# When probabilities are loaded back, and how the combine is cut, in a strided attention over images

## The chip, the cores and the metric

The kernel runs on one core of one Trainium2 chip. The metric is the device time of one execution in microseconds (us), the median of several runs.

## The reference

The input x has the shape (2, 256, 256, 256): two images, 256 by 256 pixels, 256 channels, f32. The layer is a residual one: x + conv(group_norm(x)). The conv is an outlook attention of kernel 3, stride 2, with 8 heads of 32 channels:

```python
x = x + _L0_conv_ref(_gn(x), ...)                 # _gn: 32 groups over H, W and 8 channels
# in _L0_conv_ref, B=2, h=w=128, kk=9, heads=8, hd=32
pooled = xb.reshape(B, C, h, s, w, s).mean(axis=(3, 5))        # 2x2 means
a = (pooled @ attn_w.T + attn_b) * scale, softmax over the last 9 of (8, 9, 9)
v = jnp.einsum('blpi,poi->blpo', unfold(x), Wp)                # 9 taps, 256x256 weights each
o = jnp.einsum('bnlpq,bnlqd->bnlpd', a, v)                     # 9x9 mix per position and head
y = fold(o)                                                    # overlap-add onto 256x256
y = y @ proj_w.T + proj_b
```

(Cut and partly put into words; "unfold" and "fold" are the 3x3 patches with stride 2 and their overlap-add.)

## The kernel before

A first phase computes the group statistics of both images. Then come 256 units t (NT), one for each of 128 column pairs (J) of two images. The 128 positions of a unit lie on the partitions. All engines run the same step function in a loop over t, each with its own order of work, and each step handles several units at different stages; semaphores join the engines. The stages of one unit are:

- SP loads two columns of x (`load_x`, L268); POOL subtracts the mean, ACT and DVE split x into a high and a low part (`x_hi`, `x_lo`).
- PE makes the v products in five groups (`v_group` 0 to 4, L424), ACT scales them into `vtok` (`v_out`, L561 to L567).
- SP and ACT copy v by DMA into another layout, `vg`, five DMAs each (`move_v`, L231). The wait at its head is for all nine evacuations of the unit.
- PE transposes the pooled slab (`transpose_slab`, L486) and makes the logits (`logits`, L450); DVE and ACT do the softmax in two pieces (`softmax_in`, `exp`, `softmax_out`, L674 to L701) in the tile `tl`.
- SP stores the probabilities to a scratch in DRAM (`store_probs`, L275; one DMA of 128 by 648 f32, counted by s_as in 16s), and loads them back in another layout, `ag`, with 14 small DMAs (`load_probs`, L286, counted by s_ag).
- PE combines v and probabilities in four parts (`combine` 0 to 3, L466) of 3, 3, 2 and 2 groups; part s writes bank s % 2 of `psc`, and waits until DVE has evacuated the part before the last (`y_out`, L716 and L717, counted by s_ye).
- PE projects in two halves (`project`, L477), DVE adds to the residual (`res_add`, L725), POOL loads the residual's tile, adds the bias and stores the result.

In step t, PE combines unit t, projects unit t-1, makes v of unit t+2 and the logits of unit t+3. DVE runs `softmax_out(t+3)` last in its step. SP's step t stands in this order: `move_v(t+1)`, `load_probs(t+1)`, `store_probs(t+2)`, `load_x(t+5)`; a DMA queue's waits hold up all that stands behind them. The ring of `ag` has two places, that of the scratch three. PE's order in step t is combine 0, v group 0, transposes, combine 1, first half of the projection, v group 1, combine 2, logits, combine 3, v group 2, second half of the projection, v groups 3 and 4.

`load_probs(t)` waits until the store of its own unit has landed: `wait(sp, s_as, lin(t, 16, 16))`, where lin(t, k, m) is k * t + m. The combine's first part waits for the landing of both `vg` and `ag`.

Of the kernel before, what the change touches and what calls it, by code (L numbers as in the profile page):

```python
# [15 lines left out]
NT = B * J  # L16
# [36 lines left out]
def lin(t, k, m=0):  # L53

    return k * t + m if isinstance(t, int) else (BODY * k) * t.i + (k * t.c + m)
# [7 lines left out]
def ring(t, n):  # L63
    return (t if isinstance(t, int) else t.c) % n
# [6 lines left out]
def present(t):  # L71
    return (not isinstance(t, int)) or 0 <= t < NT
# [27 lines left out]
def build(nc, x, conv_wt, attn_wt, attn_b, proj_wt, proj_b, avg_m, ident_m, out):  # L100
    with ExitStack() as ctx:
# [6 lines left out]
        def sem(name):  # L108
            return ctx.enter_context(nc.semaphore(name))
# [81 lines left out]
        s_l = sem("s_logits")  # L191
        s_sm = sem("s_softmax_steps")
        s_exp = sem("s_exp")
        s_as = sem("s_probs_stored")
        s_ag = [sem("s_ag0"), sem("s_ag1")]
        s_c = sem("s_combined")
# [7 lines left out]
        def wait(eng, s, v):  # L204
            if isinstance(v, int) and v <= 0:
                return
            eng.wait_ge(s, v)
# [27 lines left out]
        @block.sync  # L235
        def _(sp):
            sp.dma_start(avgm, avg_m).then_inc(s_w, 16)
            sp.dma_start(wvt, conv_wt.rearrange("(a p) i j o -> p a i j o", p=P)).then_inc(s_w2, 16)

            def stat_tiles(i):  # L240
                for k in range(2):
                    if not (isinstance(i, int) and i == 0):
                        sp.wait_ge(s_bn, 2 * i - 1 + k)
                    n = i % (W // STAT_W)
                    src = x.rearrange("b (a h) w c -> (b a) h (w c)", a=2)[
                        bass.ds((i // (W // STAT_W)) * 2 + k, 1), :, bass.ds(n * STAT_W * C, STAT_W * C)]
                    sp.dma_start(xt[k], src.rearrange("o h f -> (o h) f").rearrange(
                        "h (w c) -> h w c", c=C)).then_inc(s_xt[k], 16)

            stat_tiles(0)  # L250
            sp.dma_start(wa[:], attn_wt.rearrange("(a p) f -> p a f", p=P)).then_inc(s_w, 16)
            sp.dma_start(wp[:], proj_wt.rearrange("(a p) o -> p a o", p=P)).then_inc(s_w, 16)
            sp.dma_start(ab[:], attn_b.partition_broadcast(P)).then_inc(s_w, 16)
            sp.dma_start(pb[:], proj_b.partition_broadcast(P)).then_inc(s_w, 16)
            sp.dma_start(ident[:], ident_m).then_inc(s_w, 16)
            with sp.Fori(1, B * STAT_TILES // 2) as i:
                stat_tiles(i)

            sp.wait_ge(s_st, STAT_DONE)
            sp.dma_start(sstat[:, 0:1], mean_c[0:1]).then_inc(s_std, 16)  # L260
            sp.dma_start(sstat[:, 1:2], rstd_c[0:1]).then_inc(s_std, 16)

            def load_x(t):
                k = ring(t, 2)
                wait(sp, s_lo, lin(t, 1, -1))
                for a in range(2):
                    src = x_rows[bass.ds(lin(t, 2), 2), a * P:(a + 1) * P, :].rearrange("h w c -> w h c")
                    sp.dma_start(xraw[:, k, a], src).then_inc(s_xl[k], 16)  # L268

            def store_probs(t):  # L270

                k = ring(t, 2)
                wait(sp, s_sm, lin(t, SM, SM))
                dst = bass.AP(scr.tensor, ring(t, 3) * SCR + NA, [[NA, P], [1, NA]])
                sp.dma_start(dst, tl[:, k]).then_inc(s_as, 16)  # L275

            def load_probs(t):

                k = ring(t, 2)
                wait(sp, s_as, lin(t, 16, 16))  # L280
                for n in range(GT + 1):
                    lo, hi = max(0, 2 * n - 2), min(GR, 2 * n + 1)
                    at = ring(t, 3) * SCR + n * NA + (lo - (2 * n - 2)) * PF
                    src = bass.AP(scr.tensor, at, [[NF, Q], [GT * NA, NG], [1, (hi - lo) * PF]])
                    dst = ag[Q * n:Q * (n + 1), k, :, lo:hi].rearrange("p g r f -> p g (r f)")
                    sp.dma_start(dst, src).then_inc(s_ag[k], 16)  # L286

            load_x(0)
            load_x(1)
            sp.wait_ge(s_std, 32)  # L290
            with nc.allow_non_contiguous_dma(reason="a few statistics"):
                for b in range(B):
                    for k in range(2):
                        sp.dma_start(cstat[:, b, k, :],
                                     sstat[b, k, 1:C + 1].rearrange("(a c) -> c a", a=2)).then_inc(s_stl, 16)
                    src = bass.AP(sstat.tensor, (2 * b + 1) * (C + 1), [[2, P], [1, 3]])
                    sp.dma_start(vscale[:, b], src).then_inc(s_stl, 16)
            sp.wait_ge(s_zero, ZEROED)
            for k in range(3):
                sp.dma_start(scr[k].rearrange("(p f) -> p f", p=P),  # L300
                             agvg[:, 2 * NG * C:2 * NG * C + SCR // P]).then_inc(s_scr, 16)
            sp.wait_ge(s_scr, 48)

            def step(t):
                if present(t + 1):
                    move_v(sp, t + 1, 0, NG // 2)
                if present(t + 1):
                    load_probs(t + 1)
                if present(t + 2):
                    store_probs(t + 2)  # L310
                if present(t + 5) and not (isinstance(t, int) and t + 5 < 2):
                    load_x(t + 5)

            run(sp, step)

        @block.gpsimd
# [91 lines left out]
        def _(pe):  # L408
# [35 lines left out]
            def logits(t):  # L444
                k = ring(t, 2)
                wait(pe, s_pu, lin(t, 1, 1))
                wait(pe, s_sm, lin(t, SM, 1 - SM))
                for n in range(2):
                    for a in range(2):
                        last = nc.tensor.matmul(psl[:, n, 0:NA // 2], pooled[:, k, a],  # L450
                                                wa[:, a, n * (NA // 2):(n + 1) * (NA // 2)],
                                                start=(a == 0), stop=(a == 1))
                last.then_inc(s_l, 1)
# [17 lines left out]
            def project(t, h):  # L471
                k = ring(t, 2)
                wait(pe, s_ye, lin(t, 4, 4))
                wait(pe, s_ra, lin(t, 2, h))
                for n in range(2):
                    for a in range(2):
                        last = nc.tensor.matmul(psp[:, n], y3[:, k, a, n, 1 + h * P:1 + (h + 1) * P], wp[:, a],  # L477
                                                start=(a == 0), stop=(a == 1))
                last.then_inc(s_pj, 1)
# [13 lines left out]
            def step(t):  # L493
                here, ahead = present(t), present(t + 2)
                if here:
                    combine(t, 0)
                if ahead:
                    v_group(t + 2, 0)
                if present(t + 4):
                    transpose_slab(t + 4)  # L500
                if here:
                    combine(t, 1)
                if present(t + -1):
                    project(t + -1, 0)
                if ahead:
                    v_group(t + 2, 1)
                if here:
                    combine(t, 2)
                if present(t + 3):
                    logits(t + 3)  # L510
                if here:
                    combine(t, 3)
                if ahead:
                    v_group(t + 2, 2)
                if present(t + -1):
                    project(t + -1, 1)
                if ahead:
                    v_group(t + 2, 3)
                    v_group(t + 2, 4)
# [89 lines left out]
        def _(dve):  # L609
# [119 lines left out]
            def step(t):  # L729
                here, behind = present(t), present(t + -1)  # L730
                if here:
                    y_out(t, 0)
                if present(t + 3):
                    x_lo(t + 3)
                if here:
                    y_out(t, 1)
                if behind:
                    res_add(t + -1, 0)
                if here:
                    y_out(t, 2)  # L740
                if present(t + 3):
                    softmax_in(t + 3)
                if here:
                    y_out(t, 3)
                if behind:
                    res_add(t + -1, 1)
                if present(t + 3):
                    softmax_out(t + 3)
# [28 lines left out]
```

## Time and profile before

| | us |
|---|---|
| median of 3 runs | 5069.82 |
| runs | 5066.87 to 5079.14 |
| the profiled execution, its own time | 5096.31 |
| its span, first to last instruction | 5094.5 |

The profile is of one execution, on one core. Times in its rows are counted from the span's start. PE is TensorE, with its weight loads apart as PEld; DVE is VectorE, ACT ScalarE, POOL GpSimd, SP SyncE. SPq, ACTq and POOLq mark instructions that only issue a DMA. An idle time of an engine stands in brackets, with what ended it. PEclk, or clock, is the granted share of TensorE's full clock.

### The profile page before, as it was taken

How to read it: one execution, taken by the hardware profiler on the slowest of the kernel's cores; microseconds unless marked ns; L12 is line 12 of the kernel's file. 1: busy time of each engine (PE TensorE's matmuls, PEld its weight loads, DVE VectorE, ACT ScalarE, POOL GpSimd, SP SyncE). 2: the span in 40 equal slices, each digit the busy share in tenths (PEclk: the TensorE clock that was granted, in tenths of full speed). 3: DMA queues.
4: the chain of work that ended last, by engine and by line, in shares of the span. 5: the costliest groups of instructions: out<-in, count | busy, mean ns of one | idle time of the engine just before them, and what ended most of it. 6: DMA issues, size and time to landing. Idle time of an engine off the chain costs nothing.

```text
span 5094.5 us, 150314 instructions
## 1 busy us (share of the span) xinstructions
PE 4476.4 (88%) x56848; PEld 3590.9 (70%) x56848; DVE 3567.5 (70%) x6996; ACT 1570.7 (31%) x3334; POOL 2187.8 (43%) x1807
## 2 busy tenths in 40 slices
PE   0003999999999999999999999999999999999998
PEld 0002777777777777777777777777777777777776
DVE  7887666666666766666766767667667666776774
ACT  0001333333333333333333333333333333333332
POOL 0002444444444444444444544444444444444443
PEclk9999999999999999999999999999999999999999
DMA  9784777787778877777778877778778777877785
GB/s 360 308 351 161 224 224 226 226 229 228 226 221 228 230 223 221 228 219 228 228 226 230 232 225 226 227 224 229 223 218 229 223 230 228 231 229 225 225 228 166
DMA packets 1000694, 1179.74 MB, mean 232 GB/s; under 512 B 416580, under 2 KB 863944, under 8 KB 995784
## 3 DMA queue, kind: packets, MB, share of 16 engines
q1 hardware_dynamic: 715400, 607.59, 39.8%
q0 software_dynamic: 110656, 402.70, 24.3%
q10 hardware_dynamic: 174080, 160.50, 13.8%
q8 instruction: 534, 8.75, 0.7%
q14 instruction: 24, 0.20, 0.0%
HBM read 627.02 MB, written 220.18 MB: 166 GB/s over the span
## 4 chain that ended last, share of the span: by engine, by line
PE 59%; SPq 21%; DMA 10%; issue 5%; DVE 4%; ACT 1%; DVEq 0%; POOL 0%; ACTq 0%
PE psv L424 23%; PE psc L466 15%; PE psp L477 12%; SPq L286 11%; SPq L231 10%; PE psl L450 8%; DMA agvg<-scr_probs 6%; DMA agvg<-in_x 4%; DVE res L616 2%; ACT vtok L567 1%; PE psx L486 1%; DVE slab L616 1%; DVE slab L623 1%; DVE agvg L652 0%; DVEq L616 0%
## 5 line engine op out<-in xcount | busy, mean ns | idle before, releaser
L466 PE MATMUL psc<-agvg 126*32 126x78 f32 x40960 | 1204.0, 251 | 122.9 <-DMA agvg<-scr_probs 83.9
L466 PEld LDWEIGHTS psc<-agvg 126*32 126x32 f32 x40960 | 962.3, 112 | 416.5 <-issue 375.4
L367 POOL TENSOR_TENSOR res<-res,pb 128x1024 f32<-128x1024 f32 (+1 forms) x256 | 640.4, 2502 | 1331.7 <-DVE res L725 1315.8
L424 PE MATMUL psv<-wvh,xl 128*128 128x256 f32 (+1 forms) x3072 | 1189.9, 387 | 7.9 <-ACT vtok L561 5.6
L424 PE MATMUL psv<-wvl,xh 128*128 128x256 f32 (+1 forms) x3072 | 1038.9, 338 | 18.1 <-issue 18.1
L424 PE MATMUL psv<-wvh,xh 128*128 128x256 f32 (+1 forms) x3072 | 1037.1, 338 | 0.0
L477 PE MATMUL psp<-wp,y 128*128 128x256 f32 x4096 | 996.7, 386 | 2.1 <-DVE res L725 2.1
L565 ACT ACTIVATE vtok<-psv,vscale 128x256 f32<-128x256 f32 x768 | 363.8, 474 | 1692.1 <-PE psv L424 1692.1
L477 PEld LDWEIGHTS psp<-wp,y 128*128 128x128 f32 x4096 | 757.9, 190 | 148.6 <-issue 45.0
L561 ACT ACTIVATE vtok<-psv,vscale 128x256 f32<-128x256 f32 x768 | 338.8, 475 | 1325.6 <-issue 1083.0
L424 PEld LDWEIGHTS psv<-wvh,xl 128*128 128x128 f32 x3072 | 579.5, 189 | 152.3 <-issue 87.2
L725 DVE TENSOR_TENSOR res<-psp,res 128x512 f32<-128x512 f32 (+1 forms) x512 | 353.7, 691 | 465.7 <-PE psp L477 463.1
L424 PEld LDWEIGHTS psv<-wvh,xh 128*128 128x128 f32 x3072 | 579.6, 189 | 89.2 <-issue 19.8
L360 POOL DMA_DIRECT2D res<-in_x x254 | 183.5, 723 | 1045.5 <-DMA out_y<-res 1015.3
L450 PE MATMUL psl<-wa,pooled 128*128 128x324 f32 x2048 | 628.0, 450 | 0.0
L424 PEld LDWEIGHTS psv<-wvl,xh 128*128 128x128 f32 x3072 | 581.1, 189 | 58.5
L693 DVE TENSOR_TENSOR quart<-half 128x144 f32<-128x144 f32 x256 | 601.6, 2350 | 8.8
L716 DVE TENSOR_TENSOR y<-psc,y 128x156 f32<-128x156 f32 x1016 | 294.8, 290 | 401.3 <-PE psc L466 393.8
L674 DVE TENSOR_TENSOR tl<-psl,ab 128x648 f32<-128x648 f32 x256 | 213.2, 833 | 475.5 <-PE psl L450 475.5
L334 POOL TENSOR_TENSOR xraw<-xraw,gmean 128x1024 f32<-128x1024 f32 x256 | 508.8, 1988 | 36.6 <-DMA xraw<-in_x 31.2
L450 PEld LDWEIGHTS psl<-wa,pooled 128*128 128x128 f32 x2048 | 369.1, 190 | 169.4 <-issue 42.9
L717 DVE COPY y<-psc 128x312 f32<-128x312 f32 (+1 forms) x1024 | 429.0, 419 | 10.0 <-PE psc L466 10.0
(70 smaller groups left out, 3973.8 us busy)
## 6 DMA issues: line engine op xcount, KB each, us to landing
agvg<-in_x SPq DMA_DIRECT2D x32, 4096.0 KB, 12.7
slab<-in_x POOLq DMA_DIRECT2D x256, 512.0 KB, 5.6
xraw<-in_x SPq DMA_DIRECT2D x512, 256.0 KB
res<-in_x POOLq DMA_DIRECT2D x254, 512.0 KB, 7.1
out_y<-res POOLq DMA_DIRECT2D x254, 512.0 KB
agvg<-vtok ACTq DMA_DIRECT2D x1024, 126.0 KB
agvg<-vtok SPq DMA_DIRECT2D x1024, 126.0 KB
scr_probs<-tl SPq DMA_DIRECT2D x256, 324.0 KB, 3.4
```

What stands on the lines that cost most here:

```text
L231: eng.dma_start(vg[at:at + Q * (hi - lo), k, g], src).then_inc(s_vg[k], 16)
L286: sp.dma_start(dst, src).then_inc(s_ag[k], 16)
L334: nc.gpsimd.tensor_tensor(cols, cols, mean, ALU.subtract).then_inc(s_xm, 1)
L367: nc.gpsimd.tensor_tensor(tile, tile, pb[:].unsqueeze(1).unsqueeze(1).broadcast_to([P, 2, n, C]), ALU.add).then_inc(s_rb, 1)
L424: last = nc.tensor.matmul(psv[:, bank, at * C:(at + n) * C], x_part[:, k, 2 * a + row, first:first + P], w_part[:, a, ki, kj].rearrange("p ...
L450: last = nc.tensor.matmul(psl[:, n, 0:NA // 2], pooled[:, k, a], wa[:, a, n * (NA // 2):(n + 1) * (NA // 2)], start=(a == 0), stop=(a == 1))
L466: last = nc.tensor.matmul(psc[part, s % 2, n // 4, 3 * GR * (g - g0):3 * GR * (g - g0 + 1)], vg[0:KP, k, g, n * HD:(n + 1) * HD], probs[:, n],
L477: last = nc.tensor.matmul(psp[:, n], y3[:, k, a, n, 1 + h * P:1 + (h + 1) * P], wp[:, a], start=(a == 0), stop=(a == 1))
L565: nc.scalar.activation(vtok[:, k, 3 * ki + 2], psv[:, bank, 0:C], ACT.Copy, scale=vscale[:, b, ki:ki + 1]).then_inc(s_vev, 1)
L693: nc.vector.tensor_tensor(quart[:], half[:, 0:2], half[:, 2:4], ALU.add).then_inc(s_sm, 1)
L717: nc.vector.tensor_copy(y3[:, k, :, 1:3, rows], y[:, :, 1:3]).then_inc(s_ye, 1)
L725: nc.vector.tensor_tensor(tile, psp[:, 2 - n:], tile, ALU.add).then_inc(s_ra, 1)
```

## The change

`load_probs` moves to the end of SP's step and one unit further ahead: step t loads unit t+2 instead of t+1. It no longer waits for the store of its unit, but for the logits of the unit after it (s_l at t+2+2 = t+4, that is `logits(t+3)`); the last unit, which has no such successor, waits for all stores and for the combine of the unit before. `logits(t)` gets a wait of its own: s_as at 16 t, the landing of the stores of all units before t. On PE, combine 0 and 1 stand together at the step's head, combine 2 and 3 together behind the first half of the projection; the logits follow them, and v groups 1 and 2 come behind the logits. DVE's `y_out` is paired in the same way.

```diff
             def load_probs(t):
                 k = ring(t, 2)
-                wait(sp, s_as, lin(t, 16, 16))
+                if isinstance(t, int) and t == NT - 1:
+                    wait(sp, s_as, 16 * NT)
+                    wait(sp, s_c, 4 * (t - 1))
+                else:
+                    wait(sp, s_l, lin(t, 1, 2))
...
             def step(t):                        # SP
                 if present(t + 1):
                     move_v(sp, t + 1, 0, NG // 2)
-                if present(t + 1):
-                    load_probs(t + 1)
                 if present(t + 2):
                     store_probs(t + 2)
                 if present(t + 5) and not (isinstance(t, int) and t + 5 < 2):
                     load_x(t + 5)
+                if present(t + 2):
+                    load_probs(t + 2)
...
             def logits(t):                      # PE
                 wait(pe, s_pu, lin(t, 1, 1))
                 wait(pe, s_sm, lin(t, SM, 1 - SM))
+                wait(pe, s_as, lin(t, 16))
...
                 if here:                        # PE, step
                     combine(t, 0)
+                    combine(t, 1)
                 if ahead:
                     v_group(t + 2, 0)
                 if present(t + 4):
                     transpose_slab(t + 4)
-                if here:
-                    combine(t, 1)
                 if present(t + -1):
                     project(t + -1, 0)
+                if here:
+                    combine(t, 2)
+                    combine(t, 3)
+                if present(t + 3):
+                    logits(t + 3)
                 if ahead:
                     v_group(t + 2, 1)
-                if here:
-                    combine(t, 2)
-                if present(t + 3):
-                    logits(t + 3)
-                if here:
-                    combine(t, 3)
-                if ahead:
                     v_group(t + 2, 2)
...
                 if here:                        # DVE, step
                     y_out(t, 0)
+                    y_out(t, 1)
                 if present(t + 3):
                     x_lo(t + 3)
-                if here:
-                    y_out(t, 1)
                 if behind:
                     res_add(t + -1, 0)
                 if here:
                     y_out(t, 2)
+                    y_out(t, 3)
                 if present(t + 3):
                     softmax_in(t + 3)
-                if here:
-                    y_out(t, 3)
                 if behind:
                     res_add(t + -1, 1)
```

## Rows read from the trace of the kernel before

**Rows 1.** Span and mean granted clock of the core.

```profile
core 0: 5094.5 us, clock 0.996
```

**Rows 2.** One window over the steps: busy time by engine, clock, DMA share, GB/s.

```profile
480.00:5050.00 4570.00, 4431.19 (x56410) 3555.38 (x56412) 3147.48 (x5839) 1552.19 (x3308) 2150.24 (x1768) 1.00 0.79 225
```

**Rows 3.** Waits, whole span: total us, times, longest.

```profile
PE psc L466 <- DMA agvg<-scr_probs: 83.9, 108, 5.2
```

**Rows 4.** Timeline of PE, one step: start, us, line, operation, count, idle before.

```profile
1028.76 1.37 PE L466 MATMUL psc<-agvg 126*32 126x78 f32 x48
1030.06 0.39 PE L424 MATMUL psv<-wvh,xl 128*128 128x256 f32 x1
...
1031.90 1.37 PE L466 MATMUL psc<-agvg 126*32 126x78 f32 x48
1033.20 1.99 PE L477 MATMUL psp<-wp,y 128*128 128x256 f32 x8
1034.84 0.47 PE L424 MATMUL psv<-wvh,xl 128*128 128x256 f32 x1
...
1035.83 0.97 PE L466 MATMUL psc<-agvg 126*32 126x78 f32 x32
1036.73 2.45 PE L450 MATMUL psl<-wa,pooled 128*128 128x324 f32 x8
1039.11 0.97 PE L466 MATMUL psc<-agvg 126*32 126x78 f32 x32
1040.01 0.50 PE L424 MATMUL psv<-wvh,xl 128*128 128x512 f32 x1
...
1041.52 1.89 PE L477 MATMUL psp<-wp,y 128*128 128x256 f32 x8
1043.05 0.58 PE L424 MATMUL psv<-wvh,xl 128*128 128x512 f32 x1
...
1046.64 1.37 PE L466 MATMUL psc<-agvg 126*32 126x78 f32 x48 [0.47 <-DMA agvg<-scr_probs]
```

**Rows 5.** Timeline of SP's queue, from step to step.

```profile
1012.38 6.46 SPq L231 DMA_DIRECT2D agvg<-vtok  x5
1018.96 6.22 SPq L286 DMA_DIRECT2D agvg<-scr_probs  x14
...
1029.73 5.95 SPq L231 DMA_DIRECT2D agvg<-vtok  x5
1035.79 6.87 SPq L286 DMA_DIRECT2D agvg<-scr_probs  x14
...
1119.72 0.89 SPq L231 DMA_DIRECT2D agvg<-vtok  x1
```

**Rows 6.** Chain of waits in order of time, 1028 to 1066: start, us, what.

```profile
1060.70 4.15 DMA agvg<-scr_probs
```

**Rows 7.** Timeline of DVE, the last operation of the softmax in this step.

```profile
1030.78 0.83 DVE L701 TENSOR_TENSOR tl<-tl,one 128x648 f32<-128x648 f32 x1
```

**Rows 8.** By source line, L275 (the store of probabilities), its landing.

```profile
DMA to landing us min/median/max: 2.2/3.5/5.7
```

**Rows 9.** Timeline of POOL, the issue of the residual's load in this step.

```profile
1034.82 0.72 POOL L360 DMA_DIRECT2D res<-in_x  x1 [4.74 <-DMA out_y<-res]
```

**Rows 10.** By source line, L360 (the residual's load), its landing.

```profile
DMA to landing us min/median/max: 3.9/7.1/9.0
```

**Rows 11.** A window at the lower granted clock (third figure from the end).

```profile
3636.66:3640.07 3.41, 3.41 (x26) 0.50 0.79 185
```

**Rows 12.** Timeline of PE around this window.

```profile
3635.24 1.36 PE L466 MATMUL psc<-agvg 126*32 126x78 f32 x48 [1.90 <-DMA agvg<-scr_probs]
3636.53 0.48 PE L424 MATMUL psv<-wvh,xl 128*128 128x256 f32 x1
...
3639.71 1.45 PE L466 MATMUL psc<-agvg 126*32 126x78 f32 x48
```

**Rows 13.** By source line, L231: issue of one DMA, ns min/median/max.

```profile
L231 SPq DMA_DIRECT2D agvg<-vtok x1280: 799/976/3076, 477.0 to 5053.7; - x183
```

## The prediction

> **What bounds the kernel now.** I read the core's span and clock first [rows 1], then one window over all steps, without the statistics phase ahead of them: PE is busy for 4431 of 4570 us, 97%, and the DMA engines for 0.79 at 225 GB/s [rows 2]. Then the waits, for what PE lacks when it does stand: the one large entry inside the steps is the combine, which waits for the probabilities' loads 108 times, for 83.9 us in all [rows 3]. Then the timeline of PE over one step, from combine to combine [rows 4]; I call the start of a step's first combine T, here 1028.76. The four parts of the combine take 1.30, 1.30, 0.90 and 0.90 us, group 0 of v with the slab's transposes 1.84, the first half of the projection 1.64, group 1 0.99, the logits 2.38, group 2 1.51, the second half of the projection 1.53, groups 3 and 4 3.12 (1043.05 to 1046.17, where the wait of 0.47 begins). The sum is 17.4 us: PE without a wait. The timeline of SP gives what a step really takes: from 1012.38 to 1119.72 it begins six steps, 17.89 each [rows 5]. So only about 0.5 us of a step is not PE's own work, and the chain of waits, cut to two steps, says where it comes from: between combine and combine it goes through SP's issues of `move_v` (L231) and `load_probs` (L286), and from the last load's issue 4.15 us go until it has landed [rows 6]. SP's queue is the second bound, close behind PE: 0.97 from T to the first `move_v`, some 13 of issue, 4 of landing make over 18. That is what the change touches.
>
> **The change, part by part.** *The loads.* `load_probs` goes from the place right behind `move_v` to the end of SP's step, for one unit further ahead. Its 14 DMAs are the same, and in their new place they have more than a step until their combine. So the wait of [rows 3] should go: a gain of up to 83.9 us.
>
> *The store and the load of x.* They move ahead of `load_probs` and past its 14 issues, so the store of unit t+2 is issued right behind `move_v`'s five DMAs. `move_v` begins 0.97 behind T (1029.73 against 1028.76), and from its first issue to the next DMA SP needs 6.58 and 6.06 us in the two steps shown, 6.3 on the mean [rows 4, 5]. The store so goes out at T + 7.3. Its data is ready by then: the last step of the softmax ends at 1031.61, T + 2.9 [rows 7]; in both orders it follows the second half of the projection, which ends 3.1 us ahead of the step's end, so it stays near T + 2.9, hidden behind `move_v`; it would cost only from T + 7.3 on.
>
> *The new wait on PE.* `logits(t+3)` waits until s_as has reached 16(t+3), which counts the stores of units 0 to t+2, and the last of these is the store just named, issued in the same step. In the new order PE comes to the logits after combine 0 and 1, group 0, transposes, projection, combine 2 and 3: 1.30 + 1.30 + 1.84 + 1.64 + 0.90 + 0.90 = 7.9 us behind T [rows 4]. The store has barely been issued then. Everything behind the logits on PE (groups 1 to 4, a projection) waits too, and with group 4 the evacuation on which SP's next `move_v` waits. That closes a loop: evacuation, `move_v`, store, its landing, logits, the rest of PE's step, evacuation.
>
> *How long the store takes to land.* Today it takes 2.2 at least, 3.5 in the median and 5.7 at most [rows 8], but behind the small loads of the probabilities. In its new place five copies of up to 126 KB stand ahead of it on SP's queue and five more run on ACT's. The nearest row for a large transfer begun at that moment of the step is the load of the residual, issued 6.1 us behind T, which takes 7.1 in the median [rows 9, 10]. I take the middle between 3.5 and 7.1, 5.3, and keep both (and 2.2) as ends. The DMA rate bears the middle out: `move_v`'s 1.25 MB on both queues, the 0.5 MB of the output's store, which is on its way until shortly before the residual's load [rows 9], and the store's own 0.33 MB take 9.2 us at the 225 GB/s of the steps [rows 2]; counted from one shortest landing, 2.2, behind `move_v`'s start, that ends at T + 12.4, 5.1 behind the store's issue. On the order within a queue the Trainium skill, "DMA: Bandwidth & Descriptors", section "Queues, rings and completion order", says that each DMA engine takes a ring's descriptors in the order in which they were put there. By that rule the 3.5 of today is too short for the new place; by the 3.5 the step below would be 21.6 and not 23.4.
>
> *The loop, added up.* 0.97 to `move_v`, 6.3 of issue, 5.3 of landing: the logits start at T + 12.6, a stall of 4.7 us. Then logits 2.38, group 1 0.99, group 2 1.51, projection 1.53, groups 3 and 4 3.12. The sum is 22.1 us a step against 17.89.
>
> *The clock.* A stall of this length may lower PE's clock. After a wait of 1.90 us in front of the combine at 3635.24, the granted clock was 0.50 (1.2 of 2.4 GHz) from 3636.66 to 3640.07, and group 0 with the transposes took 3.18 us there, 1.34 more than at full clock [rows 4, 11, 12]. The new stall is over twice as long and comes in every step; the work right behind it, logits and groups, lies on the loop. I put 1.3 a step on it, with nothing as the lower end and 1.7 (half of such a stretch) as the upper: 23.4 us. The Trainium skill, "TensorE: Matmul & The Clock Gate", section "HAM oscillation — how this bites in real kernels", tells of a kernel that waits for a DMA in every tile and so starts each tile at the lower clock. This is a rule that speaks against the change; by it the step is 23.4, and without it 22.1.
>
> *The load's new wait on SP.* `load_probs(t+2)` waits for the same logits and holds up what follows on SP, `move_v` of the next step. Its 14 issues take 6.22 and 6.87 us [rows 5]; the next evacuation comes 7.15 + 0.97 = 8.1 behind the logits. I cost it at nothing: PE's groups hide it. If the issues took over 8.1 us, the excess would be added to each step.
>
> *Combine and `y_out` in two blocks.* The banks are two, so combine 0 and 1 need only the last unit's evacuations, and combine 2 starts at T + 6.1, when DVE, free from T + 2.9 on, has run `y_out` 0 and 1. DVE is not on the loop. Fewer changes between kinds of matmul may save some tenths ahead of the stall, which the stall takes back: nothing.
>
> **The rivals.** *The store lands as early as today* (3.5). For it speaks that half of today's stores do [rows 8], with SP's queue not empty ahead of them either; against it, that what stands ahead now is 1 KB rows by the hundred, with ACT's beside them. Step 21.6 with the clock's loss, 3.7 more than now, times 254 steps 940: about 6010. Without the clock's loss 20.3: 5680.
>
> *The clock holds.* For it: PE waited over 100 times in front of a combine [rows 3], up to 5.2 us, and the mean clock of the whole span is still 0.996 [rows 1]. Against it: those waits are 0.8 us long on the mean, the new one 4.7. 22.1, 4.2 more, times 254: about 6140.
>
> *No stall: faster.* The store would have to be down by T + 7.9. With the shortest landing of 2.2, `move_v`'s five issues must take under 4.7 us. The shortest single issue is 0.80 [rows 13], five of them 4.0, so it is not excluded; against it, the two steps shown took over 6, and the median issue is 0.98. Then the probabilities' wait is gone and PE's 17.4 is the step: 0.49 less, times 254, 124 us: 4945. From a sum of issue and landing of 6.9 us on, the stall decides.
>
> *Worse.* The landing is that of the residual's load, 7.1, and the clock costs 1.3 to 1.7: 25.2 to 25.6, 6920 to 7030.
>
> **How the numbers follow.** The profiled execution took 5096 us (span 5094.5 [rows 1], the rest lies around it), 26 above the median of the runs, 5070. 23.4 less 17.89 is 5.5; with 254 steps that have all their parts, 1400 us more: 6496 by the profiled execution, 6470 by the median. Chances: this case 0.5; landing as today with the clock's loss 0.18, without it 0.04; the clock holds 0.12; worse 0.1; no stall 0.04, and a stall as large as the gain 0.02. The range goes from 5680 (3.5 and no loss of clock) to 6950 (7.1 with 1.3). Under 0.3% (15 us) a measurement of this kernel cannot tell from no change; faster 0.04, same 0.02, slower 0.94.
>
> **What the changed profile would show.** The waits of the combine for the probabilities' loads gone; in their place an idle time of 3 to 6 us of PE in front of the logits (L450's successor), in nearly every step, ended by the DMA of the store. SP's `move_v` beginning every 22 to 24 us. A mean granted clock of about 0.93. Landing of the store around 5 us. The prediction is wrong if `move_v` is issued in under 5 us or the store lands in under 3, if the clock stays at 1.0 (then 6140), or if SP comes to `move_v` late because `load_probs` is not yet issued.

## The result and the profile after

The changed kernel takes 6929.02 us in the median (6916.34 to 6929.44, 4 runs) against 5074.48 of the kernel before, measured beside it: ratio 1.3639, 95% interval 1.3591 to 1.3686. The forecast was 6470 with a range of 5680 to 6950, so the time lies inside, near the upper end, and 460 us above the likeliest value. (One of the six runs of version e7 below took 5125.34 us at a clock of 0.909, against 0.988 to 0.992 in the other five, and is left out of its time and ratio.)

First the window over the steps of the kernel after, to be held against [rows 2], and the mean clock, against [rows 1].

```profile
480.00:6870.00 6390.00, 4808.58 (x56312) 3874.79 (x56312) 3158.65 (x5836) 1601.04 (x3305) 2149.39 (x1765) 0.86 0.56 161
```

```profile
core 0: 6926.8 us, clock 0.872
```

PE is busy for 75% of the window instead of 97%, at a lower clock; the DMA engines went from 0.79 to 0.56. No engine is near a bound, so something waits. The list of waits (total in us, times, longest) says what.

```profile
PE psl L455 <- DMA scr_probs<-tl: 1529.4, 255, 13.0
```

The combine's wait for the probabilities [rows 3] is gone, and PE waits in front of the logits (L455, L450 before) for the store of the probabilities, 255 times, 6.0 us each in the mean. The timeline of PE over one step of the kernel after, from combine to combine (most matmuls of the v groups and the transposes left out):

```profile
2012.73 2.54 PE L471 MATMUL psc<-agvg 126*32 126x78 f32 x96
2015.21 0.39 PE L428 MATMUL psv<-wvh,xl 128*128 128x256 f32 x1
...
2016.96 1.89 PE L482 MATMUL psp<-wp,y 128*128 128x256 f32 x8
2018.78 1.78 PE L471 MATMUL psc<-agvg 126*32 126x78 f32 x64
2027.94 4.68 PE L455 MATMUL psl<-wa,pooled 128*128 128x324 f32 x8 [7.38 <-DMA scr_probs<-tl]
2031.95 0.89 PE L428 MATMUL psv<-wvh,xl 128*128 128x256 f32 x1
...
2034.72 1.89 PE L482 MATMUL psp<-wp,y 128*128 128x256 f32 x8
2036.26 0.58 PE L428 MATMUL psv<-wvh,xl 128*128 128x512 f32 x1
...
2039.31 2.58 PE L471 MATMUL psc<-agvg 126*32 126x78 f32 x96
```

Up to the logits the step is as in [rows 4], a little shorter. Then 7.38 us of nothing, and 4.01 us from the start of the logits to the next matmul (2027.94 to 2031.95) instead of 2.38. This step, 26.6 us, is longer than the mean one below. The same step on SP's queue shows what PE waits for:

```profile
2013.70 6.18 SPq L231 DMA_DIRECT2D agvg<-vtok  x5
2020.00 0.93 SPq L275 DMA_DIRECT2D scr_probs<-tl  x1
2021.22 2.83 SPq L268 DMA_DIRECT2D xraw<-in_x  x2
2032.66 5.14 SPq L290 DMA_DIRECT2D agvg<-scr_probs  x14
2040.28 5.85 SPq L231 DMA_DIRECT2D agvg<-vtok  x5
```

With T = 2012.73, `move_v` begins at T + 0.97 and the store goes out at T + 7.27, both as forecast. The chain of waits, in order of time, has the landing in one piece:

```profile
2020.00 7.90 DMA scr_probs<-tl
2027.90 0.04 issue
2027.94 4.68 PE psl L455 x8
```

By source line, the landing of all the stores, against [rows 8], and the logits' matmuls (duration in ns min/median/max, then first and last start):

```profile
DMA to landing us min/median/max: 3.0/6.7/9.3
```

```profile
L455 PE MATMUL psl<-wa,pooled x2048: 436/747/910, 453.5 to 6857.5; 128*128 128x324 f32 x187
```

The store takes 6.7 us in the median instead of 3.5 (7.9 in the step shown). The first of the logits' matmuls starts at 453.5 and the last at 6857.5, for 256 units, so a step is (6857.5 - 453.5) / 255 = 25.1 us, 7.2 more than before. One window inside the stall and one over the logits that follow it:

```profile
2025.00:2028.00 3.00, 0.06 (x1) 0.06 (x1) 0.00 (x0) 0.00 (x0) 0.00 (x0) 0.50 0.91 335
2028.00:2031.95 3.95, 3.95 (x8) 2.53 (x9) 0.00 (x0) 0.00 (x0) 0.00 (x0) 0.50 0.17 67
```

Read two things here. The granted clock is 0.50, the lower of the two levels, in the stall and through all of the logits. And the DMA engines are 0.91 busy at 335 GB/s while PE waits, and 0.17 when it works again: the stall falls into a burst of transfers, of which the store is only one.

### The profile page after: what moved, and what is told of

It is laid out like the page before. It is cut to its first block, busy times and chain, and to the rows that moved or that the text cites. A ratio compares the mean times of both kernels' runs of the same rounds, so it can differ in the third digit from the quotient of the medians.

```text
span 6926.8 us, 150315 instructions
## 1 busy us (share of the span) xinstructions
PE 4859.7 (70%) x56848; PEld 3914.6 (57%) x56848; DVE 3577.6 (52%) x6996; ACT 1620.6 (23%) x3334; POOL 2190.5 (32%) x1807
## 3 DMA queue, kind: packets, MB, share of 16 engines
q0 software_dynamic: 110656, 402.70, 17.4%
## 4 chain that ended last, share of the span: by engine, by line
PE 41%; DMA 27%; SPq 23%; issue 3%; DVE 3%; ACT 2%; DVEq 0%; ACTq 0%; POOL 0%
DMA scr_probs<-tl 24%; SPq L231 23%; PE psv L428 19%; PE psl L455 16%; PE psp L482 6%; DMA agvg<-in_x 3%; ACT vtok L569 2%; DVE res L618 1%; DVE slab L618 1%; DVE slab L625 0%; DVE agvg L654 0%; DVEq L618 0%; SPq L207 0%; ACT vtok L567 0%; ACTq L207 0%
## 5 line engine op out<-in xcount | busy, mean ns | idle before, releaser
L455 PE MATMUL psl<-wa,pooled 128*128 128x324 f32 x2048 | 1114.0, 720 | 1529.4 <-DMA scr_probs<-tl 1529.4
L455 PEld LDWEIGHTS psl<-wa,pooled 128*128 128x128 f32 x2048 | 624.4, 320 | 1891.4 <-DMA scr_probs<-tl 1477.5
L428 PE MATMUL psv<-wvh,xl 128*128 128x256 f32 (+1 forms) x3072 | 1231.4, 401 | 0.0
L471 PE MATMUL psc<-agvg 126*32 126x78 f32 x40960 | 1116.3, 252 | 69.5 <-issue 63.1
L471 PEld LDWEIGHTS psc<-agvg 126*32 126x32 f32 x40960 | 986.5, 112 | 257.3 <-issue 250.5
L428 PE MATMUL psv<-wvl,xh 128*128 128x256 f32 (+1 forms) x3072 | 1058.9, 345 | 0.0
L428 PE MATMUL psv<-wvh,xh 128*128 128x256 f32 (+1 forms) x3072 | 1055.5, 344 | 0.0
L482 PE MATMUL psp<-wp,y 128*128 128x256 f32 x4096 | 969.7, 380 | 2.1 <-DVE res L727 2.1
L428 PEld LDWEIGHTS psv<-wvh,xl 128*128 128x128 f32 x3072 | 617.1, 201 | 133.7 <-issue 72.5
L428 PEld LDWEIGHTS psv<-wvl,xh 128*128 128x128 f32 x3072 | 609.6, 198 | 87.0 <-issue 22.9
L428 PEld LDWEIGHTS psv<-wvh,xh 128*128 128x128 f32 x3072 | 601.4, 196 | 68.7
```

The source lines that it names most:

```text
L428: last = nc.tensor.matmul(psv[:, bank, at * C:(at + n) * C], x_part[:, k, 2 * a + row, first:first + P], w_part[:, a, ki, kj].rearrange("p ...
L471: last = nc.tensor.matmul(psc[part, s % 2, n // 4, 3 * GR * (g - g0):3 * GR * (g - g0 + 1)], vg[0:KP, k, g, n * HD:(n + 1) * HD], probs[:, n],
```

## The experiments

The theory after this reading: the whole loss is the loop that the forecast named (`move_v`, store, landing, logits, rest of the step), its time set by the store's landing, plus the clock. The main rival is that the stall only shows another bound. Open was why the landing takes 6.7: the five copies ahead on SP's own queue, or all that shares the DMA engines. All variants are of the changed kernel unless it says otherwise, and ratios are to the kernel before.

**The store first** (e1).

```diff
+                if present(t + 2):
+                    store_probs(t + 2)
                 if present(t + 1):
                     move_v(sp, t + 1, 0, NG // 2)
-                if present(t + 2):
-                    store_probs(t + 2)
```

> The changed kernel with one line moved: the store of the probabilities is issued ahead of move_v instead of behind it. Theory (the store lands late because SP's five copies stand ahead of it on its own queue): it goes out at about T + 2.9, when the softmax has ended, and lands 3 to 4 us later, before PE comes to the logits at T + 7.9; no stall, granted clock 0.99, a step of 17.4 to 17.8 us, 4950 to 5050 us, faster than both kernels. Rival (the store lands late because all queues share the DMA engines): landing stays near 6.7, a stall of 1.7 us and some loss of clock, a step of 19 to 20, 5400 to 5600 us.

Measured: 5057.34 us, ratio 0.9972 (0.9956 to 0.9988). One moved call takes the loss away. But it is only 0.3% faster than the kernel before, and the range of 4950 to 5050 was just missed. The timeline of PE (only the rows of one block of the combine) shows one reason; waits of the whole span below it, the last one of the kernel before:

```profile
1704.01 1.60 PE L471 MATMUL psc<-agvg 126*32 126x78 f32 x56 [1.94 <-issue]
...
1708.32 1.53 PE L471 MATMUL psc<-agvg 126*32 126x78 f32 x40 [2.72 <-issue]
```

```profile
PE psc L471 <- issue: 149.0, 78, 4.2
...
PE psl L455 <- DMA scr_probs<-tl: 73.0, 106, 10.8
```

```profile
PE psc L466 <- issue: 37.4, 33, 5.1
```

Here PE stands in front of a combine and again in the middle of it, and nothing that the profile shows released it ("issue"). It is the first step behind the loop's jump; of the 17 steps up to 2250 us that lose over 1 us in this way, 16 are (units 8, 14, 20 and so on to 98). These waits are 149.0 us over the span, four times as much as before (37.4). That is a new cost, taken up below. The landing was not as short as expected either (SP's queue and PE, one row each):

```profile
2009.04 0.75 SPq L275 DMA_DIRECT2D scr_probs<-tl  x1
```

```profile
2014.44 2.45 PE L455 MATMUL psl<-wa,pooled 128*128 128x324 f32 x8 [1.45 <-DMA scr_probs<-tl]
```

This store, issued right behind the small loads, let the logits go 5.4 us later. It went out at T + 3.9 (T = 2005.13), 3.4 us earlier than in the changed kernel, and that was nearly enough: 73.0 us of the stall's 1529.4 are left. The clock was back at 0.985.

**The wait on SP** (e3): the wait for the store is taken off PE and put where the stored data is read; the logits' wait that guards `ag` moves to the second load of x.

```diff
+                    if a == 1 and present(t + -3) and not (isinstance(t, int) and t < 3):   # load_x
+                        wait(sp, s_l, lin(t, 1, -1))
...
-                    wait(sp, s_l, lin(t, 1, 2))         # load_probs
+                    if isinstance(t, int):
+                        wait(sp, s_l, t + 2)
+                    wait(sp, s_as, lin(t, 16, 16))
...
-                wait(pe, s_as, lin(t, 16))              # logits
```

> The changed kernel with the wait for the store taken off the logits on PE and put on load_probs on SP, where the data is needed. Theory (the whole loss is that PE stands in front of the logits): no stall there; now SP is the bound, T + 0.97, 6.2 us of move_v, 6.7 until the store has landed, 5 to 7 of load_probs, a step of 18.2 to 20 us, 5150 to 5600 us. Rival (the stall has another cause that the wait only shows): PE still idles some 6 us a step, 6900 us.

Measured: 5079.01 us, ratio 1.0010 (0.9994 to 1.0027), better than expected. The waits of SP's queue:

```profile
SPq L294 <- DMA scr_probs<-tl: 616.3, 235, 5.5
```

The same landing is still waited for, 616 us in all, but by SP, and PE has no wait at the logits any more. So what cost 1850 us was not the store's place as such: it was that PE stood for it. The estimate for SP's own loop was too long, since SP's `move_v` took 4.3 to 5.3 us here and the store landed in 5.5 in the median. One step of SP's queue shows a short `move_v`; ACT's five issues for the same unit ran from 2017.73 to 2022.47 and were over when it began:

```profile
2027.05 4.36 SPq L231 DMA_DIRECT2D agvg<-vtok  x5
```

**The order of PE and DVE alone** (e4): the kernel before with the blocks of combine and `y_out` and the changed order of logits and v groups, SP and all waits as before.

> The kernel before with the second part of the change alone: combine and y_out in two blocks, logits and v groups in the changed order; SP's order and waits as before. Theory (the order on PE and DVE costs nothing and SP's chain stays as it was): within 0.5% of before, 5050 to 5100 us. Rival (the block order costs PE waits for y_out or an evacuation): over 1% slower, 5130 us or more.

Measured: 5036.07 us, ratio 0.9931 (0.9909 to 0.9952). Neither theory: the blocks make the kernel faster. In its timeline the logits take 2.04 us to the start of the next matmul, that of a v group, where a combine followed in the kernel before (2.38 in [rows 4]):

```profile
2038.17 2.45 PE L449 MATMUL psl<-wa,pooled 128*128 128x324 f32 x8
2040.21 0.52 PE L423 MATMUL psv<-wvh,xl 128*128 128x256 f32 x1
...
2048.16 2.54 PE L465 MATMUL psc<-agvg 126*32 126x78 f32 x96 [0.93 <-DMA agvg<-scr_probs]
```

From the combine at 2030.39 to the end of the last group at 2047.23 (where the wait of 0.93 begins) PE works 16.8 us instead of 17.4. Most of that was not gained, since two waits in front of the combine grew over the span: that for the probabilities from 83.9 to 130.0 us, as SP's chain then ends later than PE, and the issue waits from 37.4 to 91.8 us:

```profile
PE psc L465 <- DMA agvg<-scr_probs: 130.0, 134, 3.8
PE psc L465 <- issue: 91.8, 63, 6.5
```

**Filler in the stall** (e2, e5): idle matmuls ahead of the logits' wait.

```diff
+                for _ in range(FILLER):
+                    nc.tensor.matmul(psl[:, 0, NA // 2:512], wa[:, 0, 0:P], wa[:, 1, 0:512 - NA // 2],
+                                     start=True, stop=True)
                 wait(pe, s_as, lin(t, 16))
```

> The changed kernel with 34 idle matmuls per step (f32, 188 columns, into columns of psl that nothing reads) ahead of the logits' wait for the store, some 5.8 us of work inside a stall of 6.6. Theory (part of the loss is PE's clock, which falls through the idle time): granted clock near 1.0, the logits' matmuls back from 720 to 450 ns, a step of about 23.4 instead of 25.1, 6480 to 6550 us: more work, less time. Rival (the logits are slow for another reason, or the clock falls anyway): 6930 us or more.

Measured with 34: 7590.02 us. The filler was sized wrongly, 11 us a step and not 5.8, so it replaced the stall and went beyond it. It says only that the clock then stays at 0.999. The same with 17:

> The changed kernel with 17 idle matmuls per step ahead of the logits' wait (f32, 188 columns, into columns of psl that nothing reads). With 34 they took 11 us a step, two instructions each; so 17 take 5.5, inside the idle time of 6.0 that the changed kernel shows. Theory (the clock is a term of its own): granted clock near 1.0, logits at 435 ns a matmul instead of 720, a step of 22.7 to 23.3 us against 25.1, 6320 to 6480 us. Rival (the logits' slowness is not the clock's, or the filler only moves the loss): 6900 us or more.

Measured: 6507.41 us, ratio 1.2805 (1.2787 to 1.2824), that is 422 us less than without the filler, with more work done. By line, the matmuls of the logits (busy us, mean ns of one, idle before) in e5, then in the changed kernel and in the kernel before; the mean clock and the landing of e5:

```profile
L459 PE MATMUL psl<-wa,pooled 128*128 128x324 f32 x2048 | 642.5, 458 | 165.9 <-DMA scr_probs<-tl 164.7
```

```profile
L455 PE MATMUL psl<-wa,pooled 128*128 128x324 f32 x2048 | 1114.0, 720 | 1529.4 <-DMA scr_probs<-tl 1529.4
```

```profile
L450 PE MATMUL psl<-wa,pooled 128*128 128x324 f32 x2048 | 628.0, 450 | 0.0
```

```profile
core 0: 6505.8 us, clock 0.990
```

```profile
DMA to landing us min/median/max: 2.2/6.7/10.1
```

The landing was the same, 6.7 in the median. So the clock is a term of its own: 422 / 254 = 1.7 us a step net.

**Nothing ahead on the store's own queue** (e6): ACT issues all ten copies, SP's store waits for combine 2.

```diff
-                if present(t + 1):
-                    move_v(sp, t + 1, 0, NG // 2)
+                if present(t):
+                    wait(sp, s_c, lin(t, 4, 3))
...
-                    move_v(act, t + 1, NG // 2, NG)
+                    move_v(act, t + 1, 0, NG)
```

> The changed kernel with all ten copies of move_v on ACT's queue, and the store of the probabilities first on SP's, held back to the end of combine 2 (T + 7.0), about the moment at which the changed kernel issues it (T + 7.3). So nothing stands ahead of it on its own queue, while ACT's ten copies and the residual's load still share the DMA engines. Theory (the own queue's five copies make the landing late): landing 3 to 4 us, logits at T + 10.5, a step of 20.5 to 22 us, 5750 to 6100 us. Rival (the DMA engines are shared by all queues, and the store waits for them): landing 5.5 to 7, logits at T + 13 or later, 6600 to 7000 us.

Measured: 6754.30 us, ratio 1.3302 (1.3279 to 1.3325). The landing, by source line:

```profile
DMA to landing us min/median/max: 3.0/5.8/8.2
```

Of the 3.2 us that the landing had grown, 0.9 went when the copies ahead were moved to the other queue, with as much to move in all. My theory falls here and the rival stands: the store shares what carries the transfers of all queues. Whether that is the DMA engines or the memory behind them, no run separates; the window inside the stall has the engines at 0.91.

**Which of the shared traffic** (e9, e10, e12). In e9 `load_x` stands behind `load_probs`; in e10 ACT's half of the copies is left out; in e12 the load of the residual is cut to a quarter:

```diff
-                    pool.dma_start(res[:, k], columns(x, t)).then_inc(s_rl[k], 16)
+                    n = 2 if isinstance(t, int) and t < 4 else 1
+                    pool.dma_start(res[:, k, 0:n, 0:n * C], columns(x, t)[:, 0:n, 0:n * C]).then_inc(s_rl[k], 16)
```

> The changed kernel with load_x behind load_probs instead of right behind the store. Theory (the store shares the DMA engines with everything that runs beside it, the 0.5 MB of load_x that starts a microsecond later on the same queue too): landing about 5.5 instead of 6.7, a step 1 us shorter or more, 6600 to 6750 us. Rival (a queue is taken in order, so what stands behind the store does not touch it): landing 6.7, 6900 to 6960 us.

> The changed kernel without ACT's five copies of move_v, so half of v is never moved and the output lacks it; SP's five still stand ahead of the store. Theory (shared DMA engines): the landing falls by the time of 0.6 MB, to 4.5 to 5.5 us, and SP's five issues, no longer beside ACT's, may take under 5 us; a step of 20 to 22.5, 5600 to 6250 us. Rival (what counts is the own queue): landing 6 or more; by the landing alone no change, 6900, and only a shorter issue would show.

> The changed kernel with the residual's load cut from 512 to 128 KB a step (three quarters of the tile keep old values, so the output is not the reference's). POOL issues this load at T + 6.9, within half a microsecond of the store. Theory (the store shares the DMA engines with all that is in flight, this load too): landing 5.5 to 6 instead of 6.7, a step 0.7 to 1.2 us shorter, 6620 to 6750 us. Rival (this load does not matter to the store): landing 6.5 or more, 6880 us or more.

Measured: 6906.52, 6095.64 and 6563.11 us. The landings of e9, e10 and e12, in this order, each by source line of its own kernel:

```profile
DMA to landing us min/median/max: 2.6/6.7/9.1
```

```profile
DMA to landing us min/median/max: 2.8/5.9/7.8
```

```profile
DMA to landing us min/median/max: 2.9/5.3/8.2
```

What stands behind the store on its queue (e9) does not touch it: the landing is 6.7 as before, and the time 0.3% less. The residual's load on POOL's queue, 0.38 MB less of it, takes 1.4 us off the landing, more than leaving out the five copies of ACT (0.8, e10) or moving those of SP (0.9, e6). The step falls by as much, 366 / 254 = 1.4 us. That fits with the row of this load [rows 10] being a better guide (7.1) than the store's own [rows 8]. In e10 a larger part of the gain of 3.3 us a step is elsewhere, in SP's five issues, which no longer run beside ACT's; by source line in e10 and in the changed kernel, and one step of SP's queue in e10:

```profile
L231 SPq DMA_DIRECT2D agvg<-vtok x1280: 799/826/2052, 479.8 to 6057.0; - x183
```

```profile
L231 SPq DMA_DIRECT2D agvg<-vtok x1280: 799/982/3102, 482.3 to 6890.9; - x183
```

```profile
2015.17 4.42 SPq L231 DMA_DIRECT2D agvg<-vtok  x5
```

The median issue is 826 ns against 982, and the five took 4.3 to 4.4 us instead of 5.9 to 6.4.

**The jump** (e7, e8, e11): the loops unrolled by 12 or 60 units instead of 6 (`BODY = 12`, `Fori(0, 10)`), with e1's order (e7, e11) and with the kernel before (e8).

> The kernel with the store ahead of move_v (second loop of this study's versions), its loops unrolled by 12 units instead of 6, so that the program jumps back half as often. Theory (every sixth step takes 21 to 23 us because PE waits for its own instructions behind the jump, in the dense combine block at the step's head; the other steps take 16.8): a mean step of 17.3 instead of 17.8, 4920 to 4970 us. Rival (every sixth step is slow for a reason of the data or the DMA): 5050 us as with 6.

> The kernel before, its loops unrolled by 12 instead of 6, as the control of the run beside it. Its sixth steps are 1.7 us longer than the others (19.5 against 17.6). Theory: half of them gone, 0.15 us a step, 5025 to 5050 us; the gain is smaller than with the two blocks because only one part of the combine stands at the loop's head. Rival (unrolling helps or hurts any order alike): the same gain as beside it, some 110 us.

> The version with the store ahead of move_v, unrolled by 60 units. With 12, one step in twelve still takes 24 us and the others 17.06 in the median. Theory (PE waits for its instructions only behind a jump): the mean step falls from 17.55 to 17.1, 4850 to 4900 us. Rival (a longer program is fetched no better, the stalls come wherever the combine's block stands): 4980 us or more.

Measured: e7 4978.65 us (median of five runs), ratio 0.9811 (0.9797 to 0.9824); e8 5067.72, 0.9977 (0.9966 to 0.9988); e11 4912.37, 0.9670 (0.9650 to 0.9689). The combine's waits of e7 and the combine's group of e11 (idle behind the second bar):

```profile
PE psc L471 <- issue: 60.1, 28, 3.6
```

```profile
L471 PE MATMUL psc<-agvg 126*32 126x78 f32 x40960 | 1112.6, 253 | 16.2 <-issue 10.6 <-DMA agvg<-vtok 5.3
```

The issue waits in front of the combine go from 149.0 us with 40 jumps to 60.1 with 20 and 10.6 with 4, and the time with them (ratios 0.9972, 0.9811, 0.9670), though e7 ends 9 us above its range and e11 12. For the kernel before, the unrolling is worth 0.2% only. That e8 gains much less is as the theory had it, though it ends 18 us above its range. That PE runs short of instructions there, and that the dense block at the loop's head is why, is argued, and not shown by a run with the block elsewhere. Against the block as the whole reason stands that the same order on PE gave issue waits of 63.1 us in the changed kernel, 91.8 in e4 and 149.0 in e1. e11 beats both kernels, by 3.3% and 29%.

## Why the prediction was right, and where its sizes were off

*The loop* was right in each link: `move_v` at T + 0.97, the store at T + 7.3, logits waiting for its landing in 255 of 256 units, the wait for the probabilities gone, and `move_v` not late by the loads (in the step shown they are issued by 2037.80, and `move_v` begins at 2040.28). e1 and e3 break the loop at two different places, and both bring the time back to that of before.

*The landing* was the first mis-sized term: 5.3 forecast, 6.7 measured, 1.4 us a step or some 360 us. The step that failed is the middle between two rows. The upper of them, the residual's load, was nearly the price, and e12 shows that this very load is the largest of the parts tried of what holds the store up. The sentence on the order within a queue, which I had put beside it, does not carry the difference: with its queue empty the store still took 5.8 (e6). What the same section of the Trainium skill ("DMA: Bandwidth & Descriptors", "Queues, rings and completion order") says on arbitration, that an engine goes round between the queues that have work for it, fits e6, e10 and e12 (5.8, 5.9 and 5.3 against 6.7).

*The clock* was the second: 1.3 forecast with 1.7 as the upper end, about 2.2 measured. The logits' matmuls were busy for 1114.0 us in the kernel after against 628.0 in the one before, which is 1.9 us a step; the v groups' matmuls (L428, L424 before) were busy for 3345.8 against 3265.9, another 0.3. In the step shown the low level covers the whole of the logits. The mean granted clock was 0.872 and not the 0.93 forecast. The filler, which gives the clock back and still adds waits of its own, gains 1.7 net. The section of the Trainium skill, "TensorE: Matmul & The Clock Gate", that the forecast named against this change was borne out: the logits took 720 ns a matmul in the mean against 450, so the clock fell in nearly every step.

*The blocks* were costed at nothing, with a saving only ahead of the stall. That was wrong: PE's own work shrinks by 0.6 us a step (e4), 0.5 of it behind the stall and so on the loop. In e4 it is worth 0.7%, since the waits in front of the combine take the rest.

Together: 22.1 + 1.4 of landing - 0.5 of the blocks + 2.1 to 2.3 of clock gives 25.1 to 25.3, the 25.1 of the profile. 7.2 times 254 is 1830; with the span before, 5094.5, that is 6925, and the span after is 6926.8.

*The rivals*: that the store lands as early as today (6.7 against 3.5), that the clock holds (0.872), and that there is no stall (255 of them) all fell with the profile. The case called worse (landing 7.1, step 25.2 to 25.6, 6920 to 7030) is what came, nearly; it had 0.1. So the time lies inside the range partly by luck: the upper end, 6950, was priced with a landing of 7.1 and a clock loss of 1.3, and a landing that was shorter, a clock loss that was larger and the blocks' saving came to the same sum.

## What to carry to other kernels

Before a wait moves to the engine that is the bound, add up the chain that leads to it inside one step: a DMA issued a moment earlier is the last thing the fullest engine should stand for. Price its landing by a transfer that is in flight at the same moment, not by its own landing in another place. Count a stall of several us on TensorE twice, once as itself (6.0 us a step here) and once in the clock of the work behind it (2.2); and look where an independent issue can simply go first, as the store could here.

## What the runs showed of the hardware that was not expected

- Two queues that issue copies side by side slow each other's issue: five copies took SP 4.3 to 4.4 us without ACT's (e10), 4.36 in e3, where ACT's were over before and nothing was left out, and 5.9 to 6.4 beside ACT's (the changed kernel); ACT alone issued ten in 8.78 (e6).
- From the start of the same eight logits matmuls to the next matmul it is 2.04 us when a v group follows them and 2.38 when a combine does, with the same mean of 450 ns a matmul; the combine in two blocks of 96 and 64 matmuls lowers its busy time from 1204.0 to 1116.3 us over the span.
- In the first step behind the loop's jump PE stood in the combine for nothing that the profile shows: in e1's order 149.0 us in 40 rounds of the loops, 60.1 in 20 and 10.6 in 4; in the kernel before, with a block half as long at the loop's head, 37.4 in 40. That it waits for its own instructions there is argued, not shown.
